# Multi-head latent attention: the last two score tiles of each first query row, 384 and 256 keys wide instead of 512 and 128

**Profile.** The page is one execution under the profiler, slowest core; times in us unless marked ns, Lnnn a source line. Parts: engine busy times, 40 slices in busy tenths (PEclk is TensorE's granted clock), DMA queues, the critical chain, the costliest instruction groups (busy, mean ns, idle before and its releaser), DMA issues. The chain is left out here.

```text
span 1748.8 us, 27070 instructions
## 1 busy us (share of the span) xinstructions
PE 1657.4 (95%) x9030; PEld 1395.1 (80%) x9030; DVE 1179.8 (67%) x2755; ACT 819.9 (47%) x1295; POOL 963.6 (55%) x595
## 2 busy tenths in 40 slices
PE   6889999889999998999999999999999999999996
PEld 5667777677777777888888888888888888888885
DVE  6546777676677766667766776667767677677663
ACT  4434445344554444354444555444454544544452
POOL 4663444435555554565655656556665565646554
PEclk9899999999999999999999999999999999999998
DMA  7848887667666666565555555656656465655553
GB/s 287 321 174 240 277 259 233 214 165 197 175 157 157 157 179 195 156 200 155 147 158 154 159 151 157 199 145 192 169 131 166 118 163 149 157 139 142 148 128 102
DMA packets 117375, 309.08 MB, mean 177 GB/s; under 512 B 28786, under 2 KB 29299, under 8 KB 115956
## 3 DMA queue, kind: packets, MB, share of 16 engines
q1 hardware_dynamic: 89008, 227.04, 45.2%
q10 hardware_dynamic: 28228, 80.31, 16.7%
HBM read 113.25 MB, written 34.60 MB: 85 GB/s over the span
## 5 line engine op out<-in xcount | busy, mean ns | idle before, releaser
L1458 POOL TENSOR_TENSOR pT<-pT,pT_h 128x1024 fp32r<-128x1024 f32 x320 | 689.2, 2183 | 421.3 <-ACT pT_h L1349 418.9
L1211 DVE TENSOR_SCALAR_CACHE_REDUCE probs<-p_score 128x512 f32<-128x512 f32 (+3 forms) x640 | 380.8, 601 | 334.9 <-PE p_score L1138 217.3
L1328 ACT ACTIVATE probs<-probs,neg_max 128x128 f32<-128x128 f32 (+15 forms) x256 | 307.4, 1201 | 406.3 <-DVE neg_max L1217 329.1
L1349 ACT ACTIVATE pT_h<-pT 128x1024 fp32r<-128x1024 f32 x320 | 291.3, 963 | 228.2 <-PE p_out L1158 171.3
L1233 DVE STREAM_TRANSPOSE turned<-probs 128x1024 f32<-128x1024 f32 (+7 forms) x384 | 341.5, 915 | 41.7 <-ACT probs L1328 36.6
L1158 PE MATMUL p_out<-pT_h,V_h 128*128 128x256 f32 (+3 forms) x1024 | 300.5, 293 | 11.6 <-POOL pT L1458 11.3
L1158 PE MATMUL p_out<-pT,V_h 128*128 128x256 f32 (+3 forms) x1024 | 303.3, 296 | 0.0
L1158 PE MATMUL p_out<-pT_h,V_l 128*128 128x256 f32 (+3 forms) x1024 | 303.0, 296 | 0.0
L1138 PE MATMUL p_score<-Kp,qp_h 128*128 128x512 f32 (+3 forms) x640 | 236.3, 369 | 11.5 <-POOL qp_l L1450 11.2
L1138 PE MATMUL p_score<-Kn_h,q_h 128*128 128x512 f32 (+3 forms) x640 | 243.1, 380 | 2.2 <-PEq L272 1.6
L1138 PE MATMUL p_score<-Kn_l,q_h 128*128 128x512 f32 (+3 forms) x640 | 234.0, 366 | 0.0
(11 more groups left out here) (131 smaller groups left out, 2098.0 us busy)
## 6 DMA issues: line engine op xcount, KB each, us to landing
pT<-turned SPq DMA_DIRECT2D x384, 128.0 KB, 3.3
Wq<-wq_scr ACTq DMA_DIRECT2D x63, 512.0 KB, 4.4
Wv<-wv_scr SPq DMA_DIRECT2D x63, 512.0 KB, 4.0
pT<-turned SPq DMA_DIRECT2D x192, 112.0 KB, 3.8
pT<-turned SPq DMA_DIRECT2D x192, 96.0 KB, 2.5
pT<-turned ACTq DMA_DIRECT2D x128, 128.0 KB, 3.9
Wp<-wp_scr SPq DMA_DIRECT2D x31, 512.0 KB, 4.8
pT<-turned SPq DMA_DIRECT2D x192, 80.0 KB, 2.8
```

Source lines behind the costliest of these rows:

```text
L1211: dve.tensor_scalar(probs[row % ROW_RING][:, b * CW:b * CW + width], p_score[n % SCORE_RING][:, 0:width], SCALE, LOWEST, ALU.mult, ALU.max ...
L1328: act.activation(probs[row % ROW_RING][:, 0:width], probs[row % ROW_RING][:, 0:width], ACT.Exp, bias=neg_max[p][:, i:i + 1], scale=1.0, ac ...
L1349: act.activation(high.rearrange("p r t i q -> p r t (i q)"), low.bitcast(F32).rearrange("p r t i q -> p r t (i q)"), ACT.Copy).then_inc(p_ ...
L1458: pool.tensor_tensor(low.rearrange("p r t i q -> p r t (i q)"), low.bitcast(F32).rearrange("p r t i q -> p r t (i q)"), high.bitcast(F32). ...
```

**Timings so far.**

| what | value |
|---|---|
| median of 3 runs | 1756.08 us (1755.11 to 1757.51) |
| the profiled execution: its own time, and its span | 1750.59 us, 1748.8 us |
| TensorE matmul busy (PE) | 1657.4 us, 95% |
| TensorE weight load busy (PEld) | 1395.1 us, 80% |
| VectorE busy (DVE) | 1179.8 us, 67% |
| ScalarE busy (ACT) | 819.9 us, 47% |
| GpSimd busy (POOL) | 963.6 us, 55% |
| PE busy in 800 to 1270 us, in 1270 to 1740 us | 467.1 of 470 us, 454.7 of 470 us |
| PE waits on GpSimd's `qp_l` before score matmuls, 370 to 720 us | 7.0 us in 15 waits |
| mean granted clock of TensorE over the span | 0.986 of full speed |

**Task.**

```python
q_lat = jnp.einsum('bshd,hdc->bshc', q_nope, wkv_b_h[:, :NOPE])
kv_cache = rmsnorm(kv_lat, kv_norm_w)
scores = (jnp.einsum('bshc,btc->bsht', q_lat, kv_cache) + jnp.einsum('bshr,btr->bsht', q_pe, k_pe)) * SCALE
causal = jnp.tril(jnp.ones((S, S), bool))
scores = jnp.where(causal[None, :, None, :], scores, NEG_INF)
attn = jax.nn.softmax(scores, axis=-1)
out_lat = jnp.einsum('bsht,btc->bshc', attn, kv_cache)
out = jnp.einsum('bshc,hdc->bshd', out_lat, wkv_b_h[:, NOPE:])
return out.reshape(B, S, N_HEADS * VDIM) @ wo.T
```

**Change tried.** A helper gives the first key and the width of each score tile. In the first row (`i == 0`) of chunks two to four (`j > 0`) the last two tiles begin at `512 * (j - 1)` and `512 * j - 128` and are 384 and 256 keys wide; all others stay as they were. The number of tiles, of matmuls and of copies is the same, and so is the number of keys. The mask goes on the last 128 columns of the last tile, as before.

```diff
+def score_keys(j, i, b):
+
+    if i == 0 and j > 0 and b >= j - 1:
+        return (CW * (j - 1), 3 * P) if b < j else (CW * j - P, 2 * P)
+    return CW * b, P * (i + 1) if b == j else CW
...
             def scores(g, u):
                 j, p, n = chunk_of(g), g % 2, tiles_before(g) + u
                 i, b = u // (j + 1), u % (j + 1)
-                width = P * (i + 1) if b == j else CW
+                first, width = score_keys(j, i, b)
...
-                rows, keys = slice(i * P, (i + 1) * P), slice(b * CW, b * CW + width)
+                rows, keys = slice(i * P, (i + 1) * P), slice(first, first + width)
...
             def copy_scores(g, u):
                 j, p, n = chunk_of(g), g % 2, tiles_before(g) + u
                 i, b = u // (j + 1), u % (j + 1)
-                width = P * (i + 1) if b == j else CW
+                first, width = score_keys(j, i, b)
...
-                dve.tensor_scalar(probs[row % ROW_RING][:, b * CW:b * CW + width], p_score[n % SCORE_RING][:, 0:width],
+                dve.tensor_scalar(probs[row % ROW_RING][:, first:first + width], p_score[n % SCORE_RING][:, 0:width],
                                   SCALE, LOWEST, ALU.mult, ALU.max, accum_out=part_max[:, i, b:b + 1]).then_inc(copied, 1)
```

**Estimate beforehand.** TensorE was taken to set the pace in chunks two to four. 0.16 us for each of 48 heads, 7.7 us, less 1.4 (chunk four) and 0.6 (chunk two), left 5.7 us: 1750.4 us, between 1746.8 and 1754.6.

**Outcome.** The kernel needs nearly the same time, 0.32% less.

| | before | after |
|---|---|---|
| median, 20 runs each | 1755.63 us (1749.09 to 1766.98) | 1750.69 us (1744.0 to 1755.72) |
| ratio, after to before | | 0.9968, 95% interval 0.9953 to 0.9982 |
| span of the profiled execution | 1748.8 us | 1753.9 us |

What follows compares the result with a forecast made beforehand.

Steps and rivals of the forecast that it cites:

- The main cause: First row of a head: five matmuls of 128 columns take 0.51 us, paced most likely by weight loads; five of 256 take 0.60.
- The size of the saving: First row of each head in chunks two to four: 1.64 us becomes 1.48, saving 0.16 us, 7.7 us over 48 heads.
- nine waits on VectorE's accumulation: Chunk four: PE waits nine times for an accumulation independent of the changed tiles; the saving lengthens these waits, 1.4 us lost.
- 15 waits on GpSimd: Chunk two: PE waits 15 times for the rotary low part; 0.6 us taken off the saving, an estimate.
- Chunk three, taken as free of losses: Chunk three: its heads count with the full 0.16 us saving each; no loss to waits is taken off.
- The feared other side: All 48 heads: later last copy delays maximum, exponential and accumulations 0.1 us beyond the saving; 4.8 us slower, 1760.9 us; slower 0.05.

**Why the prediction was right in its sum and wrong in two of its terms.**

The prediction was 1750.4 us, 5.7 us gained; 1750.69 us was measured, a ratio of 0.9968 (0.9953 to 0.9982), 5.6 us.

**The main cause, as predicted: four or five matmuls of 128 columns are nearly as dear as ones of 256.** From start to start an inner matmul of a score tile takes 112 ns at 128 columns, 120 at 256, 177 at 384 and 231 at 512. So 512 and 128 cost 1.71 us and 384 and 256 cost 1.50. A split in 448 and 192 showed that it is a floor: 113 ns at 192 columns, with the weight loads following each other without a gap, 0.11 us apart (no run changed the weights alone, so that the load sets the floor is read from this spacing); undisturbed odd heads of chunk three became 0.10 us shorter with it, and 0.19 with 384 and 256. The Trainium skill ("TensorE: Matmul & The Clock Gate", section "LDWEIGHTS (loading the stationary operand)") gives the load of P columns as P / 1.2 ns, an estimate of 107 ns for 128; the traces agree, with 110 to 113 ns. The Trainium skill gives in the same page's section "Back-to-back issue gap" sustained spacings of about 81 ns at 128 columns and 131 ns at 512; here they are 112 and 231 ns, and the measurement decides.

**The size of the saving, put at 0.16 us for a head: near.** It was 0.20 us in chunk three and 0.155 in chunk four. The row taken for the tile of 512 was one right behind an output projection, 1.13 us; in chunk three, where it follows another score tile, it is 1.16.

**Chunk four, where 1.4 us were taken off for nine waits on VectorE's accumulation: right in size, incomplete in cause.** Those nine waits grew from 6.3 to 7.4 us, and the even heads of chunk four are as long as before to 0.01 us. But with the projection that waits moved one unit later, PE waited 0.77 us for GpSimd's low parts instead, and 0.95 us with the change, and even heads again did not shorten. Both waits hang on the exponential of the previous slot's last row. In odd heads PE runs the rotary projection (2.7 us) in between and comes late enough to meet neither (no such wait stands in odd heads 51 and 55); there the saving arrives, 0.13 us.

**Chunk two, where 0.6 us were taken off for 15 waits on GpSimd: the term that failed.** The prediction lost 0.6 of 16 x 0.16 = 2.6 us there; in the undisturbed heads nearly everything is lost. The prediction did not ask on which side of the wait the saving stands: the narrower tile comes before it, the wider one behind. PE reached the fourth matmul 1.38 us after the head's start both before and after; its wait for GpSimd's low rotary part grew from 0.42 to 0.60 us. Of the 0.29 us saved in the first tile 0.11 were left behind the wait, and the second tile, now 256 wide, took 0.08 us more: heads 24 to 27 kept their length to 0.06 us. What the other twelve heads brought can't be read: all of chunk two took 339.6 to 346.0 us in the eight traces, with 342.1 before and 340.1 after.

**Chunk three, taken as free of losses: failed too.** Its even heads became 0.08 us shorter and not 0.2, about 1 us less over the eight. No wait of PE is listed there, since the idle time is in its weight load, and is put down to issue. Weight load of the first value product in head 36, before and after:

```profile
817.81 0.19 PEld L1158 LDWEIGHTS p_out<-pT_h,V_h 128*128 128x128 f32 x1
```

```profile
822.81 0.19 PEld L1165 LDWEIGHTS p_out<-pT_h,V_h 128*128 128x128 f32 x1 [0.28 <-issue]
```

Counted from the head's start they are at 5.35 and 5.34 us, although PE had started the matmul before it 0.19 us sooner: it waits for the group that GpSimd finishes just before (5.24 and 5.22 us). Only 0.08 us arrive: the second value product starts 5.64 us after the head's start before and 5.56 after. No run moved GpSimd's group by itself; what the runs show beside is that the split in 448 and 192, which saves only 0.10 us at the tiles, shortened these heads by 0.07, and that 0.35 us of extra matmuls made them only 0.25 us longer.

**The test of the whole.** Two more products of 384 columns in each changed row, 0.35 us of TensorE work, made odd heads of chunks three and four 0.35 us longer and even heads of chunk four 0.00: PE has slack in the latter, and a saving before such a wait is worth nothing, whatever takes it up.

**What stays open.** The undisturbed heads add up to about 3.3 us, just inside the interval of 3.2 to 8.3 us but below its middle; with the prediction's 0.16 us per head and these losses the forecast would have been near 3 us and not 5.7. So that 5.7 was forecast and 5.6 measured is in part luck. Whether the 2 us between are real is not settled. Such a surplus came in other comparisons too: the change made in chunk two and the even heads alone, which should bring under 1 us by its heads, measured 3.3 us (0.7 to 6.0), and the split in 448 and 192 measured 4.0 (1.2 to 7.0) where its heads add up to about 1.8. These comparisons share runs and the surplus is near the noise of each. In heads that stall now and then, in chunk two and around its ends, PE may come late enough for the saving to arrive; that is argued, not shown.

**The feared other side,** a later copy delaying the row's maximum: not seen. In an even head of chunk four VectorE's last copy ran from 8.14 to 8.43 us after the head's start before and from 8.01 to 8.43 after, the maximum started at 8.47 both times, and in an odd head it came 0.22 us earlier after the change.

**What to carry to other kernels.**

Read a matmul's price from start to start at each width before choosing tiles: with these 4-byte weights anything under about 240 columns (estimated from 120 ns at 256 and the 57 ns between 256 and 384, 0.45 ns a column) costs the same 0.11 us from the second matmul of a row of them on, so no tile should be much narrower, and a remainder of 128 is better joined and split again in two medium ones. Then ask of each place whether PE waits behind it for something that began earlier; count the saving only where it doesn't, and look at the weight load's idle time too, as a wait of a matmul for its data can stand there as "issue": this engine was 95% busy, and of the heads that can be read those of chunk two and the even ones of chunk four gained nothing.

**What the runs showed of the hardware.**

The first narrow matmul behind a wider one has its successor start after its own columns (58 ns at 128, 86 at 192); the floor of 0.11 us holds from the second on. The reason is not shown: the successor's weight load is on record from the moment the first one starts, at 128 columns too. And behind the mask product of 128 columns, with its bf16 weights, the next matmul started 0.04 us later, with a load of 0.10 us where a 4-byte one is shown at 0.19 us.
